# Gate sums by a running minimum, the clamp by an affine select, inverse levels straight from PSUM, and new issue lists

### What does this kernel compute?

```python
g = jnp.cumsum(g.reshape(Bq, H, NC, CHUNK), axis=-1)
decay = jnp.where(tril, jnp.exp(g[..., :, None] - g[..., None, :]), 0.0)
M = jnp.where(stril, jnp.einsum('bhncd,bhnmd->bhncm', k_beta, k) * decay, 0.0)
T = solve_triangular(eye + M, eye, lower=True)
v_c = T @ v_beta
k_cumdecay = T @ (k_beta * jnp.exp(g)[..., None])
def step(state, inp):          # over chunks, in order
    attn = jnp.einsum('bhcd,bhed->bhce', q_i, k_i) * dec_i
    v_new = v_i - kcd_i @ state
    out_i = (q_i * jnp.exp(g_i)[..., None]) @ state + attn @ v_new
    state = state * jnp.exp(g_last) + (k_i * jnp.exp(g_last - g_i)).T @ v_new
```

### Which lines change?

- After the cumulative sums of the gates are transposed to rows, a scan on VectorE takes a running minimum along each row in place of a copy; the rows are transposed back and written over the columns, which are stored after that.
- The decay: before, GpSimd subtracted, ScalarE clamped (Relu of the negative) and took the exponential, while VectorE made a masked copy of the last four units (dq) with an exponential of its own. Now GpSimd subtracts and fills the upper triangle with -1e30 by an affine select, and one exponential serves all units. The last column of gb is copied first by VectorE (last_sum), and the product att is a step (A) of its own.
- Levels 2 and 3 of the inverse: before, VectorE copied the product under a mask into an fp32 tile XF, ScalarE made the high half of it and GpSimd the low half. Now ScalarE writes the high half straight from PSUM, block by block, and VectorE the low half. Level 1 stays.
- In level 2 the products into ta, and their evictions, take one of the two pairs of blocks (T_PAIRS).
- All issue lists and the banks of the fills are new.

```diff
+T_PAIRS = (4, 1)
 ORDER = {
     "pe":
-        "Bb.1@3 X.1.0@2 Bc.1@3 Bc.7@4 X.1.1@2 Ba.2@3 S@1 Bb.2@3 R.1@1 R.0@1 Bc.2@3 M.1.0@2 Ba.3@3 Bb.3@3 K.0@1 "
-        "K.1@1 Bc.3@3 KK.0@1 KK.1@1 KK.2@1 M.1.1@2 Ba.4@3 X.2.0@2 KK.3@1 Bb.4@3 X.2.1@2 V.3@2 Bc.4@3 M.2.0@2 "
-        "V.0@2 Ba.5@3 V.2@2 V.1@2 Bb.5@3 P.v1.0@1 Bc.5@3 X.3.0@2 O@4 Ba.6@3 M.2.1@2 P.v1.1@1 Bb.6@3 Y@4 X.3.1@2 "
-        "M.3.0@2 Bc.6@3 P.q.0@0 Ba.7@3 M.3.1@2 P.k.1@0 P.k.0@0 Bb.0@2 P.v0.1@1 P.v0.0@1 Bb.7@3 Bc.0@2 Ba.1@2 Z@3",
+        "Ba.2@3 X.1.0@2 Z@4 Bb.2@3 S@1 Bc.2@3 X.1.1@2 M.1.0@2 Ba.3@3 Bc.7@4 R.1@1 Bb.3@3 R.0@1 Bc.3@3 K.0@1 K.1@1 "
+        "X.2.0@2 KK.0@1 Ba.4@3 KK.1@1 M.1.1@2 KK.2@1 Bb.4@3 KK.3@1 X.2.1@2 Bc.4@3 M.2.0@2 V.3@2 X.3.0@2 Ba.5@3 "
+        "M.2.1@2 Bb.5@3 V.2@2 O@4 Bc.5@3 V.1@2 M.3.0@2 Ba.6@3 V.0@2 X.3.1@2 Bb.6@3 P.v1.0@1 M.3.1@2 Bc.6@3 "
+        "P.q.0@0 Bb.0@2 Ba.7@3 P.k.1@0 P.k.0@0 Bc.0@2 P.v1.1@1 Bb.7@3 Ba.1@2 P.v0.1@1 Bb.1@2 Y@4 Bc.1@2 P.v0.0@1",
...
     "pool":
-        "KK.1@1 KK.2@1 lower.0@2 KK.3@1 X.2.1@2 X.3.0@2 lower.1@2 X.3.1@2 zero.1@1 zero.0@1 diff.0@0 diff.1@0 "
-        "X.1.0@1 S@0 X.1.1@1 Bc.6@3 KK.0@0 X.2.0@1 Bc.7@3",
+        "diff.0@0 diff.1@0 X.1.0@1 S@0 Bc.6@3 X.1.1@1 KK.0@0 KK.1@0 Bc.7@3 lower.0@1 lower.1@1 KK.2@0 zero.1@0 "
+        "KK.3@0 zero.0@0",
...
 # TensorE, M
-                                    last = mm(ta[:, cols], TT16[:, t, g * GU + u, :], blocks(xi, size, 0, z, 0)[:, u],
+                                    last = mm(ta[:, cols], TT16[:, t, g * GU + u, :], blocks(xi, size, 0, z, 0)[:, u, 0:T_PAIRS[l - 1]],
...
 # TensorE, gates
+                    for q in range(ROWS):
+                        pe.wait_ge(s_rowsv, q + 1)
+                        nc.tensor.transpose((ta, tb)[q][:, 0:P], rows[:, q, :], ident).then_inc(s_back, 1)
...
 # ScalarE, decay
-                        nc.scalar.activation(gb[:, us, :], gb[:, us, :], ACT.Relu, scale=-1.0).then_inc(s_relu, 1)
-                        act.wait_ge(s_relu, NG * n + g + 1)
-                        nc.scalar.activation(gb[:, us, :], gb[:, us, :], ACT.Exp, scale=-1.0).then_inc(s_dec, 1)
-                    elif kind == "decayq":
-
-                        act.wait_ge(s_ownd, n + 1)
-                        nc.scalar.activation(dq[:], dq[:], ACT.Exp).then_inc(s_decq, 1)
+                        nc.scalar.activation(gb[:, us, :], gb[:, us, :], ACT.Exp).then_inc(s_dec, 1)
...
 # ScalarE, X
+                            for q in range(64 // size):
+                                last = nc.scalar.activation(level_block(l, q, 0), level_product(l, q, ps), ACT.Copy)
+                            last.then_inc(s_xh[g], 1)
...
 # VectorE, mask and last
-                        for u in range(ATT0, UNITS):
-                            last = v.scalar_tensor_tensor(dq[:, u - ATT0, :], gb[:, u, :], col[n % 3][:, 0, u:u + 1],
-                                                          causal[:], ALU.subtract, ALU.min)
-                        last.then_inc(s_ownd, 1)
+                        v.tensor_copy(last_sum[:], gb[:, :, CH - 1]).then_inc(s_last, 1)
...
 # VectorE, X, levels 2 and 3
+                            dve.wait_ge(s_xh[g], LV * n + l)
+                            for q in range(64 // SIZES[l - 1]):
+                                last = v.tensor_tensor(level_block(l, q, 1), level_product(l, q, ps),
+                                                       level_block(l, q, 0), ALU.subtract)
+                            last.then_inc(done, 1)
...
 # VectorE, gates
-                    v.tensor_copy(rows[:, q, :], (ta, tb)[q][:, 0:P]).then_inc(s_rowsv, 1)
+                    v.tensor_tensor_scan(rows[:, q, :], (ta, tb)[q][:, 0:P], zeros[:], 0.0, ALU.min,
+                                         ALU.min).then_inc(s_rowsv, 1)
...
 # GpSimd, diff
-                        pool.wait_ge(s_gates, n + 1)
-                        if (g + 1) * GU > ATT0:
-                            pool.wait_ge(s_ownd, n + 1)
+                        pool.wait_ge(s_last, n + 1)
+                        pool.wait_ge(ld_col[n % 3], 16 * (n // 3 + 1))
...
-                                         ALU.subtract).then_inc(s_diff, 1)
+                                         ALU.subtract).then_inc(s_sub, 1)
+                        pool.wait_ge(s_sub, NG * n + g + 1)
+                        g_.affine_select(out=gb[:, us, :], in_=gb[:, us, :], compare_op=ALU.is_ge, fill=FAR, base=0,
+                                         pattern=[[0, GU], [1, P]], channel_multiplier=-1).then_inc(s_diff, 1)
```

More of the change, by code:

```diff
@@ L76 @@
     "pe":
[4 rows of a table removed]
[4 rows of a table added]
     "act":
[4 rows of a table removed]
[4 rows of a table added]
     "dve":
[5 rows of a table removed]
[5 rows of a table added]
     "pool":
-        "KK.1@1 KK.2@1 lower.0@2 KK.3@1 X.2.1@2 X.3.0@2 lower.1@2 X.3.1@2 zero.1@1 zero.0@1 diff.0@0 diff.1@0 "
-        "X.1.0@1 S@0 X.1.1@1 Bc.6@3 KK.0@0 X.2.0@1 Bc.7@3",
+        "diff.0@0 diff.1@0 X.1.0@1 S@0 Bc.6@3 X.1.1@1 KK.0@0 KK.1@0 Bc.7@3 lower.0@1 lower.1@1 KK.2@0 zero.1@0 "
+        "KK.3@0 zero.0@0",
     "sp":
-        "TL.0@3 TL.1@3 weights@1 N.1@2 N.2@2 N.0@2 N.3@2 NB@2 wz@4 rows@1 T.0@2 wo@4 T.1@2",
+        "weights@0 rows@0 T.0@1 T.1@1 TL.0@1 TL.1@1 N.1@0 wo@3 N.2@0 N.0@0 wz@2 N.3@0 NB@0",
 }
 BANK_OF = (
-    "P.k.0:2 P.k.1:1 P.q.0:2 P.v0.0:0 P.v0.1:1 P.v1.0:2 P.v1.1:0 S:2 R.0:2 K.0:1 R.1:0 K.1:0 V.0:2 V.1:1 "
-    "V.2:0 V.3:2 KK.0:2 KK.1:0 KK.2:1 KK.3:0 X.1.0:0 X.1.1:1 X.2.0:2 X.2.1:1 X.3.0:0 X.3.1:1 Z:1 O:1 Y:2"
+    "P.k.0:1 P.k.1:2 P.q.0:1 P.v0.0:0 P.v0.1:0 P.v1.0:0 P.v1.1:2 S:0 R.0:0 K.0:2 R.1:1 K.1:0 V.0:1 V.1:1 "
+    "V.2:0 V.3:0 KK.0:2 KK.1:0 KK.2:1 KK.3:0 X.1.0:1 X.1.1:1 X.2.0:1 X.2.1:2 X.3.0:1 X.3.1:2 Z:2 O:2 Y:1"
 )
-LATER = {("gates",): ("decay", 0), ("mask",): ("S",)}
+LATER = {}
 def key(word):
@@ L275, in build @@
         XI = [sb_mid(f"XI{i}", [P, 2, GU, P], F16) for i in range(LV)]
-        XF = [sb_mid(f"XF{i}", [P, GU, 64]) for i in range(LV)]
+        XF = sb_mid("XF", [P, GU, 64])
         W = sb_mid("W", [P, BS * BS])
-        causal = sb_mid("causal", [P, P])
-        lmask = sb_mid("lmask", [P, LV, 64], mybir.dt.uint8)
+        zeros = sb_mid("zeros", [P, P])
+        lmask = sb_mid("lmask", [P, 64], mybir.dt.uint8)
         ones = sb_mid("ones", [P, 1])
@@ L310, in build @@
         s_rowsd = sem("rows_stored")
+        s_back = sem("rows_transposed_back")
+        s_cols = sem("columns_copied")
         with ExitStack() as c1:
@@ L322, in build @@
             wmod = sb("wmod", [P, KT, 6 * DM], ctx=c1)
-            ipat = sb("ipat", [P, LV, 64], ctx=c1)
-            lmask_words = sb("lmask_words", [P, LV, 64], mybir.dt.uint32, ctx=c1)
+            ipat = sb("ipat", [P, 64], ctx=c1)
+            lmask_words = sb("lmask_words", [P, 64], mybir.dt.uint32, ctx=c1)
             psA = c1.enter_context(nc.psum_tensor("psA1", [P, 4, BLK], F32))
@@ L386, in _ @@
                 g_.memset(expo[:], -0.5)
-                g_.memset(causal[:], 0.0).then_inc(s_set, 1)
+                g_.memset(zeros[:], 0.0)
                 g_.memset(W[:], 0.0).then_inc(s_set, 1)
-                pool.wait_ge(s_set, 2)
-                g_.affine_select(out=causal[:], in_=causal[:], compare_op=ALU.is_ge, fill=FAR, base=0,
-                                 pattern=[[1, P]], channel_multiplier=-1)
+                pool.wait_ge(s_set, 1)
                 g_.memset(square(W, 0, (BS + 1, BS)), 1.0)
@@ L399, in _ @@
                     g_.tensor_scalar(XI[i][:, 0], ident.unsqueeze(1).to_broadcast([P, GU, P]), C_X, None, ALU.mult)
-                    g_.tensor_copy(XF[i][:], ipat[:, i].unsqueeze(1).to_broadcast([P, GU, 64]))
+                g_.tensor_copy(XF[:], ipat[:].unsqueeze(1).to_broadcast([P, GU, 64]))
             @block.vector
@@ L440, in build @@
         s_gates = sem("gates_exp")
-        s_ownd = sem("own_diff_ready")
+        s_last = sem("last_sums_copied")
         s_diff = sem("diff_ready")
-        s_relu = sem("diff_clamped")
+        s_sub = sem("sums_subtracted")
         s_dec = sem("decay_ready")
-        s_decq = sem("own_decay_ready")
         s_col = sem("col_steps")
@@ L510, in build @@
             gb = sb2("gb", [P, UNITS, P])
-            dq = sb2("dq", [P, UNITS - ATT0, P])
+            last_sum = sb2("last_sum", [P, UNITS])
             T32 = sb2("T", [P, UNITS, P])
@@ L554, in build, with level_rows, level_block, level_product @@
             eA = T32[:, 8, 0:HV]
+            def level_rows(l, q):
+                size = SIZES[l - 1]
+                return slice((2 * q + 1) * size, (2 * q + 2) * size)
+            def level_block(l, q, z):
+                size = SIZES[l - 1]
+                return XI[l - 1][level_rows(l, q), z, :, 2 * q * size:(2 * q + 1) * size]
+            def level_product(l, q, ps):
+                size = SIZES[l - 1]
+                return ps[level_rows(l, q), :].rearrange("p (u c) -> p u c", u=GU)[:, :, q * size:(q + 1) * size]
             def tile_of(n, t):
@@ L598, in store_gates @@
```

(76 more changed lines are left out.)

7 lines of the change are left out of this document (3 added, 4 removed), and 18 rows, old and new, of the table ORDER.

### What does the profiler show before the change?

How to read it: one execution, slowest core, us unless ns; L and a number is a source line. 1 busy time by engine, 2 the same in 40 slices (tenths; PEclk the granted TensorE clock), 3 DMA queues, 4 the chain that set the end, 5 groups by cost and what they waited for, 6 DMA issues and landing times. The chain is left out here.

```text
span 1082.4 us, 30651 instructions; the slowest of 8 cores (1072.9 to 1082.4 us)
## 1 busy us (share of the span) xinstructions
PE 924.7 (85%) x9550; PEld 723.9 (67%) x9550; DVE 797.5 (74%) x1849; ACT 758.7 (70%) x1496; POOL 496.9 (46%) x435
## 2 busy tenths in 40 slices
PE   5835779898989898999999898989898989786488
PEld 4633648686868686868686777777777776664366
DVE  2536988888988888888888888888888887632231
ACT  1344877888888788878887979797979797442231
POOL 5022554554545464646455555555555555220011
PEclk7558798999999999999989999999999999886789
DMA  5023332423232323232323232323232322200330
GB/s 164 1 54 95 67 66 62 84 62 82 64 82 64 81 64 82 62 83 58 87 56 88 58 88 58 87 52 94 51 94 48 98 25 62 22 14 7 99 124 11
DMA packets 233856, 72.97 MB, mean 67 GB/s; under 512 B 180809, under 2 KB 223049, under 8 KB 231652
## 3 DMA queue, kind: packets, MB, share of 16 engines
q1 hardware_dynamic: 233700, 71.02, 28.1%
HBM read 49.36 MB, written 21.63 MB: 66 GB/s over the span
## 5 line engine op out<-in xcount | busy, mean ns | idle before, releaser
L690 PE MATMUL pp<-hT,wq 128*128 128x512 f32 (+1 forms) x448 | 196.3, 574 | 0.7 <-DVE gb L1198 0.5
L1387 POOL TENSOR_TENSOR XI<-XF,XI 128x512 f16<-128x512 f32 x96 | 125.2, 1305 | 155.4 <-ACT XI L989 155.4
L1359 POOL TENSOR_TENSOR gb<-gb,col 128x1024 f32<-128x1024 f32 x32 | 86.0, 2708 | 162.5 <-ACT eg L942 162.5
L1147 DVE SCALAR_TENSOR_TENSOR vT<-raw_v,cw,vT 128x1024 f32<-128x1024 f32 x96 | 143.5, 1496 | 0.6 <-issue 0.3
L690 PEld LDWEIGHTS pp<-hT,wq 128*128 128x128 f32 x448 | 80.3, 193 | 66.2 <-issue 64.9
L806 PE MATMUL bk<-S,kT 128*128 128x256 f32 x224 | 77.5, 429 | 45.2 <-DVE S L1246 39.3
L1028 ACT ACTIVATE yl<-bk,slc 128x128 f32<-128x128 f32 x224 | 69.8, 365 | 57.2 <-PE bk L826 54.3
L1253 DVE SCALAR_TENSOR_TENSOR S<-S,egl,bk 128x128 f32<-128x128 f32 x192 | 57.8, 342 | 67.6 <-PE bk L835 67.6
L1367 POOL TENSOR_TENSOR N<-gb,N 128x512 f16<-128x512 f32 x64 | 74.2, 1161 | 71.0 <-ACT N L974 70.0
L756 PEld LDWEIGHTS pp<-T,N 128*128 128x128 f16 x2304 | 81.9, 99 | 26.6 <-issue 18.9
L756 PE MATMUL pp<-T,N 128*128 128x64 f16 x2304 | 85.8, 195 | 16.0 <-DMA T<-block_inverses 14.6
(11 more groups left out here) (223 smaller groups left out, 2243.2 us busy)
## 6 DMA issues: line engine op xcount, KB each, us to landing
gb<-gate_rows SPq DMA_DIRECT2D x16, 1024.0 KB, 5.2
n_rows<-gb SPq DMA_DIRECT2D x64, 256.0 KB, 2.7
wq<-in_wqkv SPq DMA_DIRECT2D x16, 512.0 KB, 3.2
block_inverses<-WH SPq DMA_DIRECT2D x32, 128.0 KB, 2.2
wz<-in_wz SPq DMA_DIRECT2D x16, 256.0 KB, 3.6
wo<-in_wo SPq DMA_DIRECT2D x16, 256.0 KB, 3.2
NB<-n_rows SPq DMA_DIRECT2D x16, 128.0 KB, 3.0
T<-block_inverses SPq DMA_DIRECT2D x128, 16.0 KB, 2.6
```

The source lines that it names most:

```text
L690: last = mm(ps[:, 0:at.stop - at.start], wq[n % 2][:, kt, co:co + HD], hT[:, kt, at], start=(kt == 0), stop=(kt == KT - 1))
L1147: v.scalar_tensor_tensor(x, raw[t][:, k:k + x.shape[1]], w, x, ALU.mult, ALU.add).then_inc(s_conv[t], 1)
L1359: g_.tensor_tensor(gb[:, us, :], gb[:, us, :], col[n % 3][:, 0, us].unsqueeze(2).to_broadcast([P, GU, P]), ALU.subtract).then_inc(s_diff, 1)
L1387: g_.tensor_tensor(blocks(XI[l - 1], size, 0, 1, 0), XF[l - 1][:].rearrange("p u (q e) -> p u q e", e=size), blocks(XI[l - 1], size, 0, 0, ...
```

### How fast was the old version?

| | before |
|---|---|
| median of 3 runs | 1085.68 us (1084.26 to 1091.16) |
| the profiled execution, its time | 1083.95 us |
| its span, slowest core (all cores) | 1082.4 us (1072.9 to 1082.4) |
| mean granted TensorE clock by core | 0.905 to 0.914 of full speed |
| busy PE, weight load | 924.7 us (85%), 723.9 us (67%) |
| busy DVE, ACT, POOL | 797.5 us (74%), 758.7 us (70%), 496.9 us (46%) |
| DMA | 72.97 MB, mean 67 GB/s |

### Did it help?

Faster: a run takes 4.2% less time than it did.

| | before | after |
|---|---|---|
| median | 1086.30 us (4 runs, 1084.26 to 1091.16) | 1041.52 us (4 runs, 1039.23 to 1042.59) |
| ratio | | 0.9579, 95% interval 0.9543 to 0.9615 |
| span of the slowest core | 1082.4 us | 1041.0 us |
| mean granted clock by core | 0.905 to 0.914 | 0.926 to 0.939 |

The account below looks back on a forecast made before the run. TensorE was taken as the bound, its standstill in the recurrence removable by order. From 1085.7 us, minus 42 (standstill), minus 6 (narrower products), plus 8 (setup and selects) gave 1046 us, between 1016 and 1083.

Parts of the forecast that it names:

- TensorE sets the pace and its waits in the recurrence are what the order can take away: Full passes, 55.6 us a head: TensorE stands still 4.0 us a head, all in the recurrence over chunks; two thirds should go.
- The order, and not the arithmetic, acts on the bound; room on VectorE, ScalarE and GpSimd does not count directly: Recurrence over chunks: other products placed in TensorE's gaps bring the gain; less work on the other engines adds none directly.
- What the lighter engines lose: Per head: four VectorE masks (1.4 us), two ScalarE clamps (2.1 us), four GpSimd subtractions (5.2 us) go; two selects come.
- The sum: Whole kernel: 1085.7 us, less 42 for standing still, less 6 for narrower products, plus 8 for added work, gives 1046 us.
- Standing still: TensorE in the recurrence over chunks: 2.6 of 4.0 us a head were to go, 42 us over 16 heads.
- The narrower products into ta: TensorE, second level of the inverse: 48 products per head lose half their 64 columns, some 0.4 us a head, 6 us.
- The setup and the selects: Setup's scans, transposes back and copies, and the first head's two selects: some 8 us added.
- The strongest way to the other side, a stall between the second and the third level: M.2.0 to X.3.0: stalls at the evictions, and a late select, cost 5 us a head: 1100 us; slower had chance 0.12.

### Why was the prediction nearly right in time, and where it was wrong?

The main cause of the 44.8 us is that TensorE waits less in the recurrence over chunks. The wait of 2.7 us a head for the copy of the first state, at the change from one head to the next, is gone, and no wait as long has come in its place. It takes both halves of the change, the new order and the lighter decay, to get that:

- The order takes the copy's wait away. With the copy and R of chunk 1 (the step behind it) put back behind the k convolutions, the changed kernel took 1120.9 us, 79 us more, and TensorE waited 3.7 us a head for the copy.
- The lighter decay keeps the next wait away. Under the new lists, and with the new levels of the inverse, the whole old decay put back gave 1083.3 us (1086.3 before). There TensorE did not wait for the copy, but 2.4 us a head for yl of chunk 3: ScalarE's scaled copy of the product with the inverse, which the new state needs and which stands in its list behind the decay and the gates.
- With the new decay alone under the old lists the time was 1140.6 us, or 1125.1 us with one word better placed; with both halves it is 1041.5 us. Neither half gained more than 0.4% of the time by itself.

In the middle of the span a head takes 52.15 us in place of 54.70: 1.6 us less standing still, and 1.0 us less busy time at a clock that stays at full speed more of the time (0.99 against 0.97).

- **TensorE sets the pace and its waits in the recurrence are what the order can take away:** right for the copy, as the run with the two words put back shows. The head is 54.7 us long and not 55.6, as 500 us hold a little more than nine heads; the sum does not use that number.
- **The order, and not the arithmetic, acts on the bound; room on VectorE, ScalarE and GpSimd does not count directly:** wrong, and this is the step that failed. With only the clamp put back, 2.1 us a head on ScalarE, the time was 1057.2 us, 16 us more, by a longer wait for yl of chunk 3; with the old decay put back it was 41.8 us more. These engines are not the bound in busy time, but their lists hold the steps of the recurrence (state copy, R, yl) between convolutions, SiLU and exponentials, so what stands ahead of such a step arrives at TensorE as waiting. In the old kernel, moving words without taking work out made it slower: with the copy earlier 1117.8 us, with ScalarE's part moved too 1146.6 us, as the wait went from the copy to yl of chunk 1 and from there to a PSUM bank.
- **What the lighter engines lose:** masks, clamps and subtractions were counted, the loads of ScalarE's activation tables were not. A load of 1.28 us stands in the trace wherever ScalarE goes from SiLU to exponentials or back. In the heads there were 63 of them before and 33 after, 38 us of the 78 us that ScalarE lost, as the new list puts the gates' exponentials behind those of the decay. In the old list two loads stand at the change of heads, ahead of the SiLU of k and yl of chunk 1, and the two runs that moved words in the old kernel kept them. Fewer loads alone are not enough: with the old decay under the new lists they were 33 too, at 1083.3 us.
- **The sum:** it was near in total (1046 against 1041.5 us) with terms that were off both ways, which is in part luck. Standing still was to fall by 2.6 us a head and fell by 1.6. The narrower products into ta were to give 0.4 us a head; their busy time in ten heads fell from 42.4 to 40.5 us, 0.2 a head. The setup and the selects were to cost 8 us; the first subtraction of gb started 1.4 us earlier than before, a scan takes 0.42 us where a copy took 0.29, and the select takes 1.9 us and not 2.8. What the sum did not have is the rest of the busy time, 0.8 us a head, which goes with the higher clock.
- **The strongest way to the other side, a stall between the second and the third level:** it did not come. TensorE's new waits in the middle are all small, 4.3 us in ten heads the largest.

What the runs leave open: how much the new levels of the inverse and the narrower products bring by themselves, as every run under the new lists had them; which parts of the new lists matter beyond the two words that were put back; and whether other lists for the old operations, with fewer table loads, or other old lists with the lighter decay would gain, as only two placements of each were tried. What brings each dip of the clock was not settled either: dips began behind the sums of squares in the kernel before and at the end of the standstill where the sums were wider, but with the old decay under the new lists six of seven standstills of 2.8 us were followed by none.

### What carries over to other kernels?

An engine with a third of its time free can still be what the bound engine waits for: look at what stands ahead of the awaited step in its list, not at its busy share. Take a wait away only after following the chain through all the lists it passes: here each moved word handed the wait on, from VectorE to ScalarE and from there to a PSUM bank. Work taken out and a new order can bring next to nothing singly (here 0.4% at most) and 4% together. When a step is moved earlier, look also at what it releases on another engine, and beside which work that then runs.

### What did the runs show of the hardware that was not expected?

- VectorE and GpSimd slow one another. The k convolution, which reads two operands from SBUF, takes 1.28 us alone and 2.73 us where GpSimd's subtraction or select runs beside it; the subtraction takes 1.89 us alone and 2.74 us there. The Trainium skill, SBUF — State Buffer, section "SBUF: two separate sides", says that the two engines share a pair of ports that one instruction holds to its end, for VectorE with two SBUF inputs against a GpSimd operation that reads SBUF. The traces agree: with the old decay put back under the new lists, one mask on VectorE in each head, 0.34 us alone, took 2.0 us beside the subtraction and ended 0.1 us behind it. The convolution's 2.73 us lie between its sum with the select alone (1.09 us) and its sum with the subtraction alone. In both kernels the collision falls on v convolutions, whose mean went from 1.50 to 1.61 us without TensorE waiting for them.
- The granted clock of TensorE fell from full speed (2.4 GHz) to half (1.2 GHz) in short stretches. In the kernel before most of them began right behind the twenty products of one column, with TensorE busy throughout; with these products 48 columns wide they began at the end of a standstill of 2.7 us, at ten of eleven changes of heads. In the old kernel with the change of heads moved on two engines the clock cost much: the busy time for the same products was 53.7 us a head at a mean clock of 0.90, against 50.4 us at 0.97 in the kernel before.
